# Edge stage of a graph network on one core: 1,050-column one-hots in place of 3,200-column ones, a block of 125 nodes cut in three

## The chip, the core and the metric

The kernel runs on one core of one Trainium2 chip. TensorE (PE) multiplies matrices into PSUM, VectorE (DVE), ScalarE (ACT) and GpSimd (POOL) work on tiles in SBUF, and SyncE (SP) issues most DMAs. Each engine runs its own instruction stream; the streams meet at semaphores. The metric is the device time of one execution in microseconds (us); lower is better.

## The reference, cut to what matters

```
x: (3125, 256), src, dst: (50000,) sorted by dst, edge_attr_64: (50000, 64)
x = layernorm(x + GCN(x, src, dst))                 # three graph convolutions
x = layernorm(x + GAT1(x, src, dst))                # attention over edges
x = layernorm(x + GIN(x, src, dst, edge_attr_64))   # agg = segment_sum(x[src] + mlp(edge_attr), dst)
x = layernorm(x + GAT2(x, src, dst))                # two attention layers
mlp(e) = relu(e @ ee_w1 + ee_b1) @ ee_w2 + ee_b2
```

All four layers use one graph. So the kernel first turns the edge list into tables that the later stages read: A, for each source node the count of edges to each destination (3125 x 3125, 16-bit, `a_dram`); M, a mask of the zeros of A (`m_dram`); the degree of each node; and `e_dram`, the sum over a node's incoming edges of relu(e @ ee_w1 + ee_b1). This edge stage is what the change rewrites.

## The kernel before, in words

`stage_windows` reads `dst`, finds for each of the 25 blocks of 125 destination nodes which pairs of edge tiles touch it, writes these windows to HBM and reads them back as a row that each engine loads into registers. A tile is 125 edges, a pair is 250; there are 200 pairs, sorted by destination. `stage_edges` then loops over the blocks, and inside over the pairs of the block's window. A pair that straddles two blocks is visited in both: 223 visits.

For one visit (all names as in the code):

- SP loads the pair's features `ea` (128 x 250, 125 KB) into one of two slots. A load waits for the landing of the one before it (`s_ea`), and for the split of the pair two before.
- ACT and DVE split the features into 16-bit high and low parts: `f_hilo` and `f_low` by ACT, the lower half of `f_hilo` by DVE.
- PE computes the edge MLP into the PSUM tile `mlp` (four matmuls of 256 columns). ACT takes its relu as `r_hi`, DVE the rest as `r_lo`.
- DVE builds, for each of the two tiles, `dst_hot` (125 edges x 125 destinations) and `src_hot` (125 edges x 25 groups of 128 sources): a 1 where an edge's id equals the column's.
- PE adds, for each tile, 25 products `src_hot[:, c]^T @ dst_hot` of 125 columns into seven PSUM banks: the 3125 x 125 counts of the block. Then four matmuls add `r_hi` and `r_lo` into `esum`, the block's feature sums and degrees.

At the end of a block ACT and DVE copy the seven banks to `a_out`, DVE builds the mask `m_out` of the block before (`masks`), POOL stores `a_out`, `e_out` and `m_out`, and PE clears the seven banks with zero matmuls once they have been copied. `xs`, the node features, is loaded by SP ahead of the first `ea`. The order on each engine is the order of the code; nothing plans it.

Of the kernel before, what the change touches and what calls it, by code (L numbers as in the profile page):

```python
# [12 lines left out]
F32 = mybir.dt.float32  # L13
F16 = mybir.dt.float16
BF16 = mybir.dt.bfloat16
I32 = mybir.dt.int32
ALU = mybir.AluOpType
# [14 lines left out]
CENTER = 1562  # L32
# [33 lines left out]
def stage_windows(nc, k, dst):  # L66
# [5 lines left out]
    with ExitStack() as ctx:  # L72
# [6 lines left out]
        ones = sb("ones_w", [H, NB], F32)  # L79
        blk_lo = sb("blk_lo", [NB, 1], F32)  # L80
        blk_hi = sb("blk_hi", [NB, 1], F32)
        pair_id = sb("pair_id", [NB, 2, H], F32)
        meets = sb("meets", [NB, 2, H], F32)
        cand = sb("cand", [NB, 2, 2, H], F32)
        lohi = sb("lohi", [NB, 2], F32)
        lohi_i = sb("lohi_i", [NB, 2], I32)
        s_in, s_tab, s_diag, s_row, s_win, s_out = (sem(x) for x in (
            "w_in", "w_tables", "w_diag", "w_rows", "w_windows", "w_out"))
        rows = k.ps[0:NB, 0, 0:4 * H].rearrange("p (s h) -> p s h", s=4)
        with nc.Block() as block:  # L90
            @block.sync
            def _(sp):
                sp.dma_start(pairs_i[:], dst.rearrange("(p a e) -> p a e", a=2, e=2 * P)).then_inc(s_in, 16)
                sp.wait_ge(s_win, 1)
                sp.dma_start(k.windows_dram, lohi_i[:]).then_inc(s_out, 16)
                sp.wait_ge(s_out, 16)
                sp.dma_start(k.windows[:, 0:2 * NB], k.windows_dram.rearrange("b s -> (b s)")[None, :]).then_inc(s_out, 16)
                sp.wait_ge(s_out, 32)

            @block.gpsimd  # L100
            def _(pool):

                pool.memset(k.src_iota[:], 9999.0)
                pool.drain()
                pool.iota(k.src_iota[:, :, 0:P], pattern=[[P, NB], [1, P]], base=-CENTER, channel_multiplier=0,
                          allow_small_or_imprecise_dtypes=True)
                pool.iota(k.dst_iota[:], pattern=[[1, P]], base=0, channel_multiplier=0,
                          allow_small_or_imprecise_dtypes=True)
                pool.iota(blk_lo[:], pattern=[[0, 1]], base=0, channel_multiplier=P,
                          allow_small_or_imprecise_dtypes=True)  # L110
                pool.iota(blk_hi[:], pattern=[[0, 1]], base=P, channel_multiplier=P,
                          allow_small_or_imprecise_dtypes=True)
                pool.iota(pair_id[:], pattern=[[1, 2], [2, H]], base=1, channel_multiplier=0,
                          allow_small_or_imprecise_dtypes=True)
# [7 lines left out]
            def _(dve):  # L122
                dve.memset(ones[:], 1.0)
                dve.memset(k.windows[:, 2 * NB:], 0)
# [10 lines left out]
                dve.drain().then_inc(s_diag, 1)  # L135
                dve.wait_ge(s_row, 1)
                dve.tensor_scalar(meets[:], rows[:, 2:4, :], blk_lo[:, 0:1], None, ALU.is_ge)
                dve.drain()
                dve.scalar_tensor_tensor(meets[:], rows[:, 0:2, :], blk_hi[:, 0:1], meets[:], ALU.is_lt, ALU.mult)
# [8 lines left out]
                dve.tensor_scalar(lohi[:, 0:1], lohi[:, 0:1], float(NPAIR), float(NPAIR - 1), ALU.add, ALU.min)  # L148
# [7 lines left out]
            def _(pe):  # L156
# [4 lines left out]
                mm.then_inc(s_row, 1)  # L161


def stage_edges(nc, k, srcT, dstT, eaT, ee_w1, ee_b1, x):

# [1627 lines left out]
```

## Time and profile before

| | us |
|---|---|
| median of 3 runs | 3477.24 (3476.72 to 3480.61) |
| the profiled execution, its own time | 3476.9 |
| its span in the trace | 3475.2 |
| PE busy | 3016.4 (87%) |
| DVE busy | 2525.6 (73%) |
| ACT busy | 1374.4 (40%) |
| POOL busy | 72.3 (2%) |

The span is what the trace covers; the 1.7 us around it are the start and end of the execution. Busy times are sums over stages that have different limits, so a stage has to be read by itself. The edge stage takes the first 28% of the span.

### The profile page before, as it was taken

To read this page: it belongs to the slowest core of one execution; us is meant where nothing else is said; L and a number is where in the kernel's file an instruction comes from. 1 tells how busy PE (TensorE), PEld (TensorE's weight loads), DVE (VectorE), ACT (ScalarE), POOL (GpSimd) and SP (SyncE) were. 2 spreads that over 40 slices of the span, in tenths; PEclk is the share of its full clock that TensorE was granted. 3 is DMA by queue.
4 is the path that set the end of the run, shared out by engine and by line. 5 is a ranking of instruction groups with operands and counts; after the bars stand their busy time and mean duration, and the time that the engine had idled before them with its cause. 6 is when DMAs were issued, how large, how long until landed. Compare 5 with 4: busy or idle time off the path is not lost. (4 is left out here: it accounts for less than half of the span.)

```text
span 3475.2 us, 70545 instructions
## 1 busy us (share of the span) xinstructions
PE 3016.4 (87%) x23266; PEld 2387.2 (69%) x23267; DVE 2525.6 (73%) x4932; ACT 1374.4 (40%) x2721; POOL 72.3 (2%) x91
## 2 busy tenths in 40 slices
PE   3999999999959999977889697999995899878885
PEld 3999998888836565645767465676663677656664
DVE  4999999999922222248998444777776899679995
ACT  1333333333310000015556212666664566545553
POOL 0000000000000000000000000100000000000000
PEclk9999999999979999988999898999997899989997
DMA  1112222232333333324331452100001542144311
GB/s 60 35 45 72 72 72 91 91 103 97 106 135 120 108 119 114 120 72 157 121 101 37 135 166 79 19 0 0 0 0 55 184 123 90 48 144 128 112 55 37
DMA packets 188113, 297.63 MB, mean 86 GB/s; under 512 B 27024, under 2 KB 166535, under 8 KB 188040
## 3 DMA queue, kind: packets, MB, share of 16 engines
q1 hardware_dynamic: 179640, 253.53, 23.7%
q0 software_dynamic: 8400, 43.21, 3.3%
q8 instruction: 36, 0.59, 0.1%
q14 instruction: 37, 0.30, 0.0%
HBM read 248.73 MB, written 47.96 MB: 85 GB/s over the span
## 5 line engine op out<-in xcount | busy, mean ns | idle before, releaser
L1267 PE MATMUL ps<-h_att,t_p 125*125 125x257 f32 x3750 | 858.3, 387 | 101.0 <-DVE t_p L1224 82.0
L1267 PEld LDWEIGHTS ps<-h_att,t_p 125*125 125x125 f32 x3750 | 687.6, 189 | 263.9 <-DVE t_p L1224 144.3
L445 PE MATMUL ps<-dst_hot,src_hot 125*128 125x125 f16 x11150 | 653.4, 218 | 1.0
L445 PEld LDWEIGHTS ps<-dst_hot,src_hot 125*128 125x128 f16 x11150 | 633.5, 97 | 15.6 <-DVE src_hot L335 12.5
L335 DVE TENSOR_SCALAR src_hot<-src_iota,src_f 125x3200 f16<-125x3200 f16 x446 | 466.8, 1047 | 0.0
L1121 ACT ACTIVATE t_e<-t_rrow,q 125x625 f32<-125x625 f32 x375 | 306.0, 816 | 345.7 <-DVE t_x L1212 338.6
L385 ACT ACTIVATE r_hi<-ps 125x512 f16<-125x512 f32 x223 | 134.7, 604 | 532.2 <-PE ps L427 532.2
L1224 DVE SCALAR_TENSOR_TENSOR t_p<-t_x,t_counts 125x625 f32<-125x625 f32 x375 | 302.1, 806 | 37.9 <-PE ps L1267 26.2
L1212 DVE TENSOR_TENSOR t_x<-t_e 125x625 f32<-125x625 f32 x375 | 301.2, 803 | 37.3 <-ACT t_e L1123 33.3
L660 PE MATMUL ps<-parts_a,a_ring 125*125 125x512 f16 x1250 | 282.6, 383 | 47.9 <-DMA g_bias<-in_L_gnn_b 47.9
L1123 ACT ACTIVATE t_e<-t_rrow,q_slope 125x625 f32<-125x625 f32 x375 | 300.6, 802 | 0.0
L727 DVE TENSOR_TENSOR g_z<-ps,g_z_lo 125x256 f32<-125x256 f32 x75 | 31.8, 424 | 334.3 <-ACT g_z_lo L695 334.3
L660 PEld LDWEIGHTS ps<-parts_a,a_ring 125*125 125x125 f16 x1250 | 172.3, 138 | 147.5 <-DMA g_bias<-in_L_gnn_b 48.6
L1150 DVE SCALAR_TENSOR_TENSOR m_qmax<-m_masks,q,m_qmax 125x625 f32<-125x625 bf16 x288 | 249.5, 866 | 2.7
L695 ACT ACTIVATE g_z_lo<-ps 125x256 f32<-125x256 f32 x75 | 28.7, 383 | 479.2 <-PE ps L662 479.2
L660 PE MATMUL ps<-parts_c,a_ring 125*125 125x512 f16 x625 | 140.9, 383 | 33.5 <-DMA gi_eps<-in_L_gnn_eps 33.5
L1415 PE MATMUL ps<-mw_hi,m_ut_hi 128*125 128x512 f16 x400 | 154.5, 386 | 12.2 <-ACT m_ut_hi L1495 12.0
L338 DVE SCALAR_TENSOR_TENSOR r_lo<-ps,r_hi 125x512 f16<-125x512 f32 x223 | 153.8, 690 | 0.2 <-ACT r_hi L385 0.2
L1495 ACT ACTIVATE m_ut<-ps,mw_cols 128x125 f32<-128x125 f32 x400 | 145.6, 499 | 21.1 <-PE ps L1406 21.1
L1415 PE MATMUL ps<-mw_lo,m_ut_hi 128*125 128x512 f16 x400 | 153.1, 383 | 0.0
L425 PE MATMUL ps<-w_hi_e,f_hilo 128*125 128x256 f16 x448 | 111.9, 274 | 44.6 <-DVE f_hilo L316 44.6
L660 PE MATMUL ps<-parts_b,a_ring 125*125 125x512 f16 x625 | 141.2, 383 | 6.0 <-DMA g_bias<-in_L_gnn_b 6.0
(237 smaller groups left out, 4042.6 us busy)
## 6 DMA issues: line engine op xcount, KB each, us to landing
a_ring<-a_dram SPq DMA_DIRECT2D x100, 781.2 KB, 4.4
m_masks<-m_dram SPq DMA_DIRECT2D x75, 781.2 KB, 6.2
t_counts<-a_dram SPq DMA_DIRECT2D x75, 781.2 KB, 4.6
ea<-in_eaT SPq DMA_DIRECT2D x224, 125.0 KB, 2.1
a_dram<-a_out POOLq DMA_DIRECT2D x25, 781.2 KB, 4.0
m_dram<-m_out POOLq DMA_DIRECT2D x25, 781.2 KB, 3.7
gi_staged<-in_L_gnn_w SPq DMA_DIRECT2D x10, 512.0 KB, 6.2
xs<-in_x SPq DMA_DIRECT2D x1, 3125.0 KB
```

The lines of the kernel that those rows point to most:

```text
L335: dve.tensor_scalar(src_hot[:, i], k.src_iota[0:P], src_f[:, bass.ds(j * 2 + i, 1)], None, ALU.is_equal).then_inc(s_hot, 1)
L338: dve.scalar_tensor_tensor(r_lo[:], mlp[:], 0.0, r_hi[:, :, 0:D], ALU.max, ALU.subtract).then_inc(s_rlo, 1)
L445: mm = pe.matmul(chunk(c), src_hot[:, i, c, :], dst_hot[:, i, :], start=False, stop=False, skip_group_check=True)
L660: pe.matmul(k.ps[0:P, bank, :], a_ring[0:P, i, c * P:(c + 1) * P], parts[:, c, :], start=(c == 0), stop=False)
L1121: act.activation(e[:, m, 0, :], rrow[:, 0].rearrange("p j n -> p (j n)"), ACT.Exp, bias=k.q[:, c:c + 1])
L1123: act.activation(e[:, m, 1, :], rrow[:, 1].rearrange("p j n -> p (j n)"), ACT.Exp, bias=k.q_slope[:, c:c + 1]).then_inc(s_e, 1)
L1150: dve.scalar_tensor_tensor(qmax[:], chunk(masks, c), k.q[:, c:c + 1], qmax[:], ALU.add, ALU.max).then_inc(s_max, 1)
L1212: dve.tensor_tensor(x[:, c % 2].rearrange("p j n -> p (j n)"), e[:, m, 0, :], e[:, m, 1, :], ALU.max).then_inc(s_x, 1)
L1224: dve.scalar_tensor_tensor(p[:, p_slot(c)], x[:, c % 2], 1.0, chunk(counts, c), ALU.min, ALU.mult).then_inc(s_p, 1)
L1267: mm = pe.matmul(k.ps[0:P, j, 0:D + 1], p[:, p_slot(c), j, :], k.h[:, c, :], start=(c == 0), stop=(c == NB - 1))
L1415: pe.matmul(ps_m[1][:, n, :], ut_hi[:, 0, c, :], part_w[:, c, n * 512:(n + 1) * 512], start=(c == 0 and part_w is w2_hi), stop=False, skip ...
L1495: act.activation(ut_hi[:, 0, c, :] if high else ut[:, l, c, :], ps_u[:, c // 4, c % 4, :], ACT.Relu, bias=cols[:, 2 * l + 1, c:c + 1], sca ...
```

## The change

Counts are now built the other way round. A source id is written as 125 * high + low. A table `low_hot` (125 edges x 400 tiles x 128, 16-bit) holds for every edge the one-hot of `low`; it is built once: tiles 0 to 199 by DVE at the end of `stage_windows` (20 instructions of ten tiles), 200 to 259 by POOL there, 260 to 399 by POOL at the start of `stage_edges`. In a visit DVE builds `marks` (125 edges x 25 x 42): a 1 where `high` and the destination both match, by one comparison of a 16-bit integer iota plus the sub-block's begin with a key 2600 * high + dst. PE loads `low_hot` of the tile as weights once and streams the 1,050 columns of `marks`, in matmuls of 504, 504 and 42 columns.

A block is cut into three sub-blocks of 42, 42 and 41 destinations, so there are 75 windows. Of the 50 new inner boundaries each falls inside a pair, so 50 pairs are visited once more: 273 visits. A sub-block fills three PSUM banks at fixed places, and alternate sub-blocks use alternate halves of PSUM (`h`). The first pair of a sub-block is a code path of its own (`visit(lo, True, ...)`): its matmuls overwrite instead of add, a zero matmul clears one bank, and behind it ACT and DVE copy out the sub-block before (`empty`). `r` is now one 32-bit tile by ACT, `dst_hot` (42 columns, 32-bit) multiplies it in two 32-bit matmuls of 257 columns. `a_out` and `e_out` have two sides. The degree is stored as a column of `e_dram` and read back as 3,125 single elements at the stage's end. `xs` is loaded from POOL's queue, and SP's loads wait for `s_table`, which POOL raises.

```diff
-                pool.memset(k.src_iota[:], 9999.0)
...
+                pool.wait_ge(s_low, 1)
+                for n in range(BY_DVE, FIRST_POOL):
+                    pool.tensor_scalar(k.low_hot[:, n, :], k.lo_iota[:], k.low[:, n:n + 1], None, ALU.is_equal)
...
+                def low_ones(first, end):
+
+                    for n in range(first, end):
+                        part = slice(n * LOT, (n + 1) * LOT)
+                        dve.tensor_tensor(k.low_hot[:, part, :], k.lo_iota[:].unsqueeze(1).to_broadcast([P, LOT, PAD]),
+                                          low16[:, part].unsqueeze(2).to_broadcast([P, LOT, PAD]), ALU.is_equal)
...
                 dve.drain().then_inc(s_win, 1)
+                low_ones(0, BY_DVE // LOT)
...
+        def pairs(eng, regs, s, visit, after_first):
...
+            lo, hi = window(eng, regs)
+            visit(lo, True, lambda: next_window(eng, regs, s + 1))
+            after_first()
+            with eng.Fori(lo + 1, hi) as j:
+                visit(j, False, lambda: None)
...
+                def load(j):
+                    t = sp.snap(done)
+                    sp.wait_ge(s_flo, t + 1)
+                    sp.wait_ge(s_fcopy, t + 1)
+                    sp.wait_ge(s_ea, t * 16 + 16)
+                    sp.dma_start(ea[:, bass.ds(t % 2, 1)].rearrange("p a e -> p (a e)"),
+                                 eaT[:, bass.ds(j * (2 * P), 2 * P)]).then_inc(s_ea, 16)
...
+                        sp.wait_ge(s_table, j + 1)
+                        load(j)
...
+                    sp.dma_start(k.deg[:], k.e_dram[:, :, D].rearrange("b p -> p b")).then_inc(s_deg, 16)
+                sp.wait_ge(s_deg, 16)
...
+                pool.dma_start(k.xs[:], x.rearrange("(b p) d -> p b d", p=P)).then_inc(s_x, 16)
+                pool.sem_inc(s_table, FIRST_POOL // 2)
+                for n in range(FIRST_POOL, 2 * NPAIR):
+                    hot = pool.tensor_scalar(k.low_hot[:, n, :], k.lo_iota[:], k.low[:, n:n + 1], None, ALU.is_equal)
...
+                    dve.tensor_copy(a_out[:, side, 2 * HALF, part * W:part * W + wide], k.ps[:, 3 * h + 2, 0:wide])
+                    dve.tensor_scalar(e_out[:, side, part], esum(h), 1.0 / SCALE, None, ALU.mult).then_inc(s_out_v, 1)
...
+                            dve.wait_ge(s_used[i], t + 1)
+                            dve.tensor_scalar(marks[:, i], k.t_iota[:].rearrange("p c w -> p (c w)"), begin, key[:, tile[i]],
+                                              ALU.add, ALU.is_equal).then_inc(s_marks, 1)
+
+                        marks_of(0)
+                        marks_of(1)
+                        dve.wait_ge(s_acc, t + 1)
                         for i in range(2):
...
+                            hot = dve.tensor_scalar(dst_hot[:, i, :], k.dst_iota[:], begin, k.dst_f[:, tile[i]], ALU.add,
+                                                    ALU.is_equal)
+                        hot.then_inc(s_hot, 1)
+                        load()
                         dve.reg_add(done, done, 1)
...
+                        low_features()
...
+                        act.activation(r[:, :, 0:D], mlp[:], ACT.Relu).then_inc(s_r, 1)
+                        load()
                         act.reg_add(done, done, 1)
...
+                        features()
...
+                            for m, (c, end) in enumerate(((0, HALF), (HALF, 2 * HALF), (2 * HALF, NB))):
+                                mm = pe.matmul(k.ps[:, 3 * h + m, 0:(end - c) * W], hot, marks[:, i, c * W:end * W],
+                                               start=(first and i == 0 and m < 2), stop=False, skip_group_check=True)
                             mm.then_inc(s_used[i], 1)
...
+                            mm = pe.matmul(esum(h), dst_hot[:, i, :], r[:, i, :], start=False, stop=False,
+                                           skip_group_check=True)
+                        mm.then_inc(s_acc, 1)
```

How this moves instructions is shown at three places. First PE, one visit inside a block's loop; before, a visit ran from the 25 products of each tile to the next pair's MLP (`L445` counts, `L451` and `L453` feature sums, `L425` and `L427` MLP):

```order
L445 MATMUL ps<-dst_hot,src_hot 128x125 [waits e_hot]
L445 MATMUL ps<-dst_hot,src_hot 128x125 x24
L443 REGISTER_ALU
L445 MATMUL ps<-dst_hot,src_hot 128x125 [waits e_hot]
L445 MATMUL ps<-dst_hot,src_hot 128x125 x24
L448 REGISTER_ALU
L449 REGISTER_ALU [waits e_rlo]
L451 MATMUL ps<-r_hi,sum_hot 125x257 [waits e_sumhot]
L453 MATMUL ps<-r_lo,sum_hot 125x256
```

Now PE starts with the pair's own MLP (`L539`, `L540`), and three matmuls a tile (`L552`) stand where 25 stood:

```order
L539 MATMUL ps<-w_hi_e,f_hilo 125x256 [waits e_flo,e_fcopy]
L540 MATMUL ps<-w_low_e,f_low 125x256
L539 MATMUL ps<-w_hi_e,f_hilo 125x256
L540 MATMUL ps<-w_low_e,f_low 125x256
L549 ISA
L552 ISA [waits e_marks]
L552 MATMUL ps<-marks,low_hot 128x504 x2
L552 MATMUL ps<-marks,low_hot 128x42
L549 REGISTER_ALU
L552 ISA [waits e_marks]
L559 MATMUL ps<-r_e,dst_hot 42x257 [waits e_r,e_hot]
L559 MATMUL ps<-r_e,dst_hot 42x257
```

The 50 count matmuls of a visit become six, and the four feature sums become two of 32 bits. Second DVE, the first visit of a sub-block of the new kernel with what follows it (`L434` builds `marks`, `L441` `dst_hot`, `L413` is the low half of the next pair's features, `L421` and `L422` copy out the sub-block before):

```order
L434 TENSOR_SCALAR marks<-t_iota,begin,key 125x1050
L434 ISA [waits e_used1]
L434 TENSOR_SCALAR marks<-t_iota,begin,key 125x1050
L441 REGISTER_ALU [waits e_acc]
L441 TENSOR_SCALAR dst_hot<-dst_iota,begin,dst_f 125x42
L441 REGISTER_ALU
L441 TENSOR_SCALAR dst_hot<-dst_iota,begin,dst_f 125x42
L260 TENSOR_LOAD windows x2
L413 ISA [waits e_fhi]
L413 SCALAR_TENSOR_TENSOR f_hilo<-ea,f_hilo 64x250
L421 CAST a_out<-ps 128x42 [waits e_free]
L422 TENSOR_SCALAR e_out<-ps 42x257
```

The two copies out now stand between the next pair's features and its `marks`, 75 times, in place of a longer copy at each of 25 blocks' ends. Third POOL's queue at the head of the new edge stage, where the stage before had only the stores:

```order
L347 DMA xs<-in_x 125x25x256
L350 TENSOR_SCALAR low_hot<-lo_iota,low 125x128 x140
L358 DMA a_dram<-a_out 128x3125 [waits e_out_a,e_out_v]
L360 DMA e_dram<-e_out 42x2x257
L361 DMA e_dram<-e_out 41x257
L366 DMA m_dram<-m_out 128x3125 [waits e_store,e_masks]
```

The load of `xs` and 140 table instructions are ahead of the first block's store in this queue.

## Rows read from the trace of the kernel before

**Rows 1.** Busy time by stretch (window, length, engines busy with counts, PE clock, DMA).
```profile
55.82:954.40 898.58, 867.59 (x13113) 824.91 (x13113) 861.80 (x1706) 308.84 (x718) 50.67 (x71) 1.00 0.24 77
954.40:975.39 20.99, 0.07 (x1) 0.00 (x0) 2.77 (x5) 1.87 (x2) 2.15 (x4) 0.57 0.31 120
```

**Rows 2.** Timeline of one visit (start, length, engine, line, operation, idle before).
```profile
303.51 2.93 PE L445 MATMUL ps<-dst_hot,src_hot 125*128 125x125 f16 x50
303.70 0.60 ACT L385 ACTIVATE r_hi<-ps 125x512 f16<-125x512 f32 x1 [2.46 <-PE ps L427]
...
305.20 0.42 DVE L316 SCALAR_TENSOR_TENSOR f_hilo<-ea,f_hilo 64x250 f16<-64x250 f16 x1
...
307.16 2.93 PE L445 MATMUL ps<-dst_hot,src_hot 125*128 125x125 f16 x50
```

**Rows 3.** Groups by line and shape, first 1,150 us (busy us, mean ns).
```profile
L335 DVE TENSOR_SCALAR src_hot<-src_iota,src_f 125x3200 f16<-125x3200 f16 x446 | 466.8, 1047 | 0.0
...
L334 DVE TENSOR_SCALAR dst_hot<-dst_blk,dst_f 125x125 f16<-125x125 f16 x446 | 114.4, 257 | 15.9 <-issue 1.2 <-PE ps L445 1.2
...
L341 DVE TENSOR_SCALAR sum_hot<-dst_hot 125x250 f16<-125x250 f16 x223 | 48.9, 219 | 0.0
...
L394 ACT CAST a_out<-ps 128x1000 f16<-128x1000 f32 x50 | 47.2, 995 | 58.3 <-DVEq L325 56.3 <-PE ps L453 2.0
...
L324 DVE TENSOR_SCALAR m_out<-a_out 128x3125 bf16<-128x3125 f16 x25 | 24.5, 979 | 9.1 <-issue 6.4 <-POOLq L283 2.7
...
L355 DVE TENSOR_SCALAR e_out<-ps 125x256 f32<-125x256 f32 x25 | 10.3, 414 | 0.0
...
L531 DVE SCALAR_TENSOR_TENSOR parts_a<-parts_a,first_g 125x1280 f16<-125x1280 f16 x5 | 7.4, 1487 | 0.0
```

**Rows 4.** Timeline of PE in later stages: 16-bit and 32-bit matmuls.
```profile
1004.60 5.56 PE L660 MATMUL ps<-parts_a,a_ring 125*125 125x512 f16 x25
...
1505.69 1.03 PE L679 MATMUL ps<-g_w,g_zt 128*125 128x256 f32 x4
```

**Rows 5.** Timeline of SP's queue, from start to third feature load.
```profile
14.34 0.26 SPq L95 DMA_DIRECT2D windows_dram<-lohi_i  x1
...
19.18 0.28 SPq L237 DMA_DIRECT2D ids_i<-in_srcT  x1
...
24.75 23.09 SPq L256 DMA_DIRECT2D ea<-in_eaT  x1
...
54.40 0.39 SPq L256 DMA_DIRECT2D ea<-in_eaT  x1
...
56.76 0.35 SPq L256 DMA_DIRECT2D ea<-in_eaT  x1
```

**Rows 6.** All 224 feature loads of L256, issue to landing.
```profile
DMA to landing us min/median/max: 2.0/2.1/29.4
```

**Rows 7.** The one feature load issued between 284 and 287, beside a store.
```profile
ea<-in_eaT SPq DMA_DIRECT2D x1, 125.0 KB, 3.8
```

**Rows 8.** DMA queue from 24 to 54 us, node features loading (packets, MB, share).
```profile
q1 hardware_dynamic: 3340, 3.38, 34.2%
```

**Rows 9.** DMA queue from 1970.2 to 1971.3 us, loads of single 4-byte elements.
```profile
q1 hardware_dynamic: 1964, 0.01, 98.8%
```

**Rows 10.** POOL: its largest operation, and its store's issue (ns min/median/max).
```profile
L1344 POOL TENSOR_TENSOR loops<-loops,ident x1: 5637/5637/5637, 2174.0 to 2174.0; 125x3125 f16<-125x3125 f16 x1
...
L276 POOL DMA_DIRECT2D e_dram<-e_out x25: 549/869/1134, 213.6 to 960.5; - x25
```

**Rows 11.** Register loads of a window on DVE's sequencer (ns min/median/max).
```profile
L213 DVEq TENSOR_LOAD <-windows x52: 300/307/558, 28.2 to 937.7; - x52
```

**Rows 12.** Timeline of the stage's end.
```profile
954.39 1.89 ACT L394 CAST a_out<-ps 128x1000 f16<-128x1000 f32 x2 [2.34 <-DVEq L325]
...
959.93 0.53 POOL L275 DMA_DIRECT2D a_dram<-a_out  x1 [4.46 <-issue]
...
975.39 0.83 SPq L556 DMA_DIRECT2D a_ring<-a_dram  x2
```

More of the change, by code:

```diff
@@ L16 @@
 I32 = mybir.dt.int32
+U16 = mybir.dt.uint16
 ALU = mybir.AluOpType
@@ L232, in dram, with earlier, sub_blocks @@
             return t[b] if isinstance(b, int) else t[bass.ds(b, 1)].rearrange("a p n -> (a p) n")
+        def pairs(eng, regs, s, visit, after_first):
[4 more added lines that the diff above has]
+                visit(j, False, lambda: None)
+        def earlier(s, h, part, b, side):
+            return (s - 1, 1 - h, (part - 1) % SUBS, b if part else b - 1, side if part else 1 - side)
+        def sub_blocks(eng, body):
+            for s in range(SUBS):
+                body(s, s % 2, s, 0, 0, "low")
+            for half, first, end in (("low", 0, FIRST_HIGH // 2), ("high", FIRST_HIGH // 2, NB // 2)):
+                with eng.Fori(first, end) as it:
+                    for n in range(2 * SUBS):
+                        body(it * (2 * SUBS) + (SUBS + n), (SUBS + n) % 2, n % SUBS, it * 2 + (1 + n // SUBS),
+                             (1 + n // SUBS) % 2, half)
         with nc.Block() as block:
@@ L382, in body, with visit @@
+                def body(s, h, part, b, side, half):
+                    def visit(j, first, load):
                         t = act.snap(done)
[L383 to L385 removed]
+                        act.wait_ge(s_acc, t + 1)
+                        act.wait_ge(s_mlp, t + 2)
+                        act.activation(r[:, :, 0:D], mlp[:], ACT.Relu).then_inc(s_r, 1)
+                        load()
@@ L397, in _, with after_first @@
-                high_features(act.snap(done))
-                body(0, first=True)
-                with act.Fori(1, NB) as b:
-                    body(b)
+                        features()
+                    def after_first():
+                        if not (isinstance(s, int) and s == 0):
+                            empty(*earlier(s, h, part, b, side))
+                    pairs(act, regs, s, visit, after_first)
+                features()
+                sub_blocks(act, body)
+                t = act.snap(done)
@@ L431, in _, with body, visit @@
-                with pe.Fori(0, NB) as b:
-                    lo, hi = window(pe, regs, b)
-                    for bank in range(7):
-                        if bank == 0 or bank == 2:
-                            pe.wait_ge(s_out_a, b * 2 + (1 + bank // 2))
-                        if bank == 4 or bank == 6:
-                            pe.wait_ge(s_out_v, b * 2 + (bank // 2 - 1))
-                        pe.matmul(k.ps[:, bank, :], zero[:, 0:128], zero[:], start=True, stop=True,
-                                  skip_group_check=True)
-                    with pe.Fori(lo, hi) as j:
+                def body(s, h, part, b, side, half):
+                    def visit(j, first, load):
```

381 lines of the change are left out of this document (200 added, 181 removed).

## The prediction

> **What bounds the kernel now.** I read the busy times by stretch first. The edge loop lasts 898.6 us, from the first MLP matmul to the last, and in it PE is busy 867.6 and DVE 861.8 [rows 1]: both are full, and ACT (308.8) and POOL are not. The timeline of one visit says the same: from the start of one set of 50 count matmuls to the next is 307.16 - 303.51 = 3.65 us, of which the counts take 2.93 [rows 2]. So 223 visits make 814 us, and the 85 left are 24 block ends of some 3.4 us (copy out, mask, clear) with the first and last visit. Then the queue of SP: the features of a pair land 2.1 us after their issue [rows 6], and hidden under 3.65 that costs nothing today. When nothing but the landing holds the next load, the distance between issues is 56.76 - 54.40 = 2.36 us [rows 5]. This row will matter. Ahead of the loop stand 55.8 us of setup, most of it the first feature load, stuck behind the node features for 29.4 us [rows 5, 6]; behind it a tail of 21.0 [rows 1]. The other 2,499.8 us of the span (3475.2 - 975.39) are stages that the change leaves as they are.
>
> **The loop, visit by visit.** PE: 512 columns of 16 bits take (5.56 - 0.38)/24 = 0.216 us, so 1,050 columns take 0.443 and two tiles 0.89; the MLP's four times 256 columns 0.43. A 32-bit matmul is two records a call, each (1.03 - 0.38)/3 = 0.217 us for 256 columns [rows 4], so two calls of 257 take 0.87. PE's sum is 2.19 us in place of 3.65.
>
> DVE: between 125 and 3,200 columns a comparison grows by 0.257 ns an element (1047 and 257 ns); 250 columns with a constant in place of a pointer take 219, so a pointer is worth about 70 ns [rows 3]. `marks` with 1,050 columns and two pointers comes to 0.57 us, 0.48 when pipelined; two are 0.95. Two `dst_hot` are about 0.5, the low features 0.42 [rows 2]. Sum 1.87 us. The price of `marks` is not in the trace, since no operation there reads 16-bit integers: its lower bound is this slope, its upper one element a cycle, as 1,280 elements in 1,487 ns [rows 3], or 1.25 us. I take the lower, because its nearest rows, 16-bit comparisons with a pointer, run there. By itself: the Trainium skill's Vector Engine (DVE) Microarchitecture Reference, section 5.1, asks only that all types have two bytes, and would put it there too; no row here shows it.
>
> SP: still one load in flight, so no visit can be shorter than 2.36 us on average: 273 x 2.36 = **644 us**. I expect this chain to end last, ahead of PE's 598 and DVE's 511.
>
> On top of it:
> - Stores. A load beside a block's stores lands after 3.8 us instead of 2.1 [rows 6, 7]. The three stores of a block touch one to two loads, 2.6 us a block, and SP has no slack left to hide it: **64 us**. Bounds: 0 (hidden by the one pair of run-ahead) and 130.
> - The turn of a sub-block. PE no longer waits for the copies, since the halves of PSUM alternate. But DVE's copies (0.41 for the sums [rows 3], less than that for 42 counts) now stand ahead of the next `marks`: about 0.55 us, half of it hidden under PE's slack of 0.17 a visit; 75 x 0.28 = **21**. The mask (0.98 [rows 3]) 25 times, half hidden: **12**. ACT's copy (1.0 [rows 3]) fits between two relus, 1.2 us of work in a period of 2.4; without that cover it costs 75. Register loads (two of 0.3 us [rows 11]) lie beside queued matmuls and the load in flight; loop branches and the clearing matmul **9**.
>
> The loop comes to 644 + 64 + 21 + 12 + 9 = **750 us**, against 898.6.
>
> **Setup.** The last step of the windows' arithmetic ends before 14.34 [rows 5]; some 16 more small operations of 0.2 to 0.4 us (219 and 414 ns [rows 3]) fall partly into waits, an estimated 3 us; then DVE writes its half of the table, 20 x 1.49 = 29.8 [rows 3], beside the round trip of the windows through HBM. The stage ends near 47 instead of 19.18. The first load was issued 5.6 us into the edge stage; now it isn't queued behind the node features, which took a third of the DMA engines [rows 8], and should land after 2 to 3 us. So 47 + 5.6 + 2.5 + 1.7 for the split = 56.8, and I add 1 for the shared engines: **58**. POOL's 60 table tiles: its own rows give 5,637 ns for 3,125 elements [rows 10], so 0.23 us for 128 and some start; I take 0.35, at most 1. They end by then.
>
> One row speaks against this cover. A store's issue on POOL takes 549 ns at best and 869 in the middle [rows 10]; I read the long ones as 0.3 us of waiting beside DVE's comparisons. My sum leaves that out, since DVE has half a microsecond free in each visit; it is a rival below.
>
> The second bound: SP's first load waits for a count that POOL raises behind its `xs` DMA. If POOL is held as SP was held (23.09 us [rows 5]), the setup grows by that much.
>
> **Tail.** The last block's store went out at 959.93, 5.5 us after the last matmul, because the mask's store before it was in flight [rows 12]; with two sides it goes about 3.7 earlier. Added is the read of 3,125 single elements. 1,964 such loads kept the 16 DMA engines 98.8% busy for 1.1 us [rows 9], 8.9 ns each. The node features have the same shape, 125 by 25 runs, and used 34% of the engines [rows 8], five of 16; so 625 x 8.9 ns = 5.6 us and 2.0 to land [rows 6], **7.6**. Bounds: 4 with all engines; 30 if an element costs what a run of 1 KB did (29.4 us [rows 6] for 3,125). The tail: 21.0 - 3.7 + 7.6 + 1 for the hand-over to SP = **26**.
>
> **Sum.** 58 + 750 + 26 = 834 in place of 975.4: 141 us less. Against the profiled execution (3476.9, 0.3 under the median of 3477.24) that gives 3336. A measurement of this kernel tells some 0.2%, 7 us, from no change.
>
> **The rivals.**
> - *The loads alone set the pace.* Stores and turns vanish in the run-ahead of one pair. For it: PE (2.19) and DVE (1.87) are below 2.36. Against it: loads stay strictly one after another. The loop is about 644 + 20 = 664, the time 3250.
> - *The hand-overs add up.* `mlp`, `r`, `f_hilo`, `dst_hot` and each `marks` have one buffer, and the low features, `marks`, `dst_hot` follow each other on DVE while PE waits for the last; MLP, relu, split and feature sums form a ring over four engines. From the landing: split 0.9, two `marks` to 1.9, `dst_hot` 2.4, feature sums 3.3, next MLP 3.3, against 3.3 that the loads allow. There is no slack, so each late hop shows. With 2.75 us a visit the loop is 751 + 64 + 42 = 857, the time 3443.
> - *GpSimd and DVE hold each other.* If each of POOL's 60 and 140 table tiles holds a DVE instruction for its 0.35 us, and nothing hides it, that is 21 us in the setup and 49 in the loop: 3406. For it: the 0.3 us of [rows 10]; against it: DVE's free time. By itself: the Trainium skill's page SBUF — State Buffer, "Who interferes with whom", says that GpSimd shares a port pair with a DVE instruction that has two SBUF inputs or runs in a two-port mode, and that the second to come waits for the whole of the first; by it all 70 us are due where DVE has no slack. The row agrees with its direction.
> - *The integer one-hot runs at one element a cycle* (1.25 us). DVE then needs 2.3 + 0.5 + 0.42 = 3.2 us a visit, 874 us, and 65 for copies and masks: the loop is 940, the time 3526. The point where it decides: the time is as before when the loop takes 891, 3.0 us a visit with the 65; that is a `marks` of 1.15 us.
> - *A turn costs what a block's end costs now* (3.4 us). 75 of them are 255 instead of 42: the loop 963, time 3549. Against it: that price is the wait for copying seven banks, and the new turn copies behind one visit.
> - *The change doesn't shorten the chain at all.* Not possible by the rows: 44 of the 50 count matmuls go, and both full engines lose work.
>
> **How the numbers follow.** Forecast (3300 to 3390) 0.44; loads alone, near 3250, 0.14; hand-overs, near 3443, 0.22; GpSimd and DVE, near 3406, 0.08; one element a cycle 0.05; turns 0.04; something else, of either sign, 0.03. The predicted time is 3336. The range takes in the forecast, the upper part of the first rival and most of the second, with the setup's and the tail's upper bounds: 3262 to 3450. Faster are the first four, 0.88; slower are one element a cycle, the turns and part of the rest, 0.10; the same 0.02.
>
> **What would show it.** In the changed profile: SP waits mostly for the landing of `ea`, not for DVE; ACT's split of the features waits for the DMA; the distance of visits in the first sub-block (24 visits, nothing stored) is 2.36 to 2.5 us; `marks` is near 0.57 us; PE is busy some 80% of the loop; its granted clock stays near 1.00 of 2.4 GHz, as in the loop before; in the tail, where PE idles, it was 0.57, near the lower level of 1.2 [rows 1]. The first MLP matmul stands near 58 and the next stage starts near 834. Wrong: visits of 2.7 us and more in that first sub-block with SP waiting for the split (hand-overs), `marks` over 1 us, a first load that waits tens of microseconds for POOL, or a degree load of 30 us.

## The result, and the profile after

The changed kernel takes 3423.89 us (median of four runs, 3420.70 to 3425.32) where the kernel before took 3477.72 in the same set: a ratio of 0.9842, 95% interval 0.9830 to 0.9854. That is 54 us faster; the prediction was 141. By stretch of the profiled execution (columns as in [rows 1]; the third is the edge loop, the fourth the tail, the fifth all later stages):

```profile
0.00:69.93 69.93, 1.61 (x8) 1.34 (x9) 39.49 (x56) 0.02 (x2) 62.02 (x73) 1.00 0.03 9
69.93:84.42 14.49, 0.00 (x1) 0.03 (x1) 5.66 (x14) 1.99 (x3) 13.73 (x17) 1.00 0.33 72
84.42:899.51 815.09, 720.47 (x3897) 353.98 (x3897) 577.73 (x1537) 401.08 (x893) 140.54 (x221) 1.00 0.31 97
899.51:919.62 20.11, 0.00 (x1) 0.00 (x0) 1.50 (x3) 1.00 (x1) 2.29 (x4) 0.58 0.32 87
919.62:3423.70 2504.08, 2149.13 (x10145) 1564.41 (x10145) 1651.85 (x3185) 1062.06 (x1998) 12.16 (x4) 0.94 0.28 89
```

The windows stage (to 69.93) and the head of the edge stage make a setup of 84.4 us where 58 was predicted, the loop is 815 where 750 was, the tail 20.1 where 26 was. The later stages took 4.3 us more than before; but from the last visit's first MLP matmul to the end it is 2527.4 us here and 2523.2 to 2527.3 in the runs below, none of which edits the later stages, so I read nothing into it. The granted clock in the loop is 1.00, the level of 2.4 GHz, as before, and PE is busy 88% of it.

One steady visit, in the timeline (answers to [rows 2]):

```profile
424.82 0.32 PE L539 MATMUL ps<-w_hi_e,f_hilo 128*125 128x256 f16 x1
...
425.21 0.27 PE L540 MATMUL ps<-w_low_e,f_low 97*125 97x256 f16 x1
...
425.32 1.06 PE L552 MATMUL ps<-marks,low_hot 125*128 125x504 f16 x6
...
426.31 1.06 PE L559 MATMUL ps<-r_e,dst_hot 125*42 125x257 f32 x4
...
427.31 0.13 PEld L539 LDWEIGHTS ps<-w_hi_e,f_hilo 128*125 128x125 f16 x1 [0.41 <-issue]
427.31 0.32 PE L539 MATMUL ps<-w_hi_e,f_hilo 128*125 128x256 f16 x1
```

From MLP to MLP are 427.31 - 424.82 = 2.49 us: MLP 0.50, counts 0.99, sums 1.00, and PE waits for nobody. The prediction had 0.43 + 0.89 + 0.87 = 2.19 from the same columns at the same rate. Most of what it left out stands at two hand-overs: some 0.1 us where TensorE goes from the 128-column weights of the counts (`low_hot`) to the 42-column weights of the sums (`dst_hot`), and as much where it goes back to 125 columns, with 0.03 and 0.05 more at the matmul behind each. The last two lines show the second: the MLP's weights are not loaded while the sums run, PEld (the loading of weights) stands idle for 0.41. These 0.1 us are no wait for another engine: the step from the last count matmul to the first sum is 0.11 in visits whose relu had ended 0.2 us before, and in those whose relu had ended 0.7 before; the step from the last sum to the next MLP is 0.31 here, with the split ready some 0.3 us ahead, and with two slots (below), where it is ready 1 us ahead. Nor do they come with every change of kind: from MLP to counts nothing is lost (425.32 - 425.21 = 0.11, as between two MLP matmuls), and in the edge loop of the kernel before, where all weights have 125 or 128 columns, sums, MLP and counts follow each other at 0.11:

```profile
306.61 0.27 PE L453 MATMUL ps<-r_lo,sum_hot 125*125 125x256 f16 x1
306.71 0.27 PE L425 MATMUL ps<-w_hi_e,f_hilo 128*125 128x256 f16 x1
...
307.05 0.27 PE L427 MATMUL ps<-w_low_e,f_low 97*125 97x256 f16 x1
307.16 0.22 PE L445 MATMUL ps<-dst_hot,src_hot 125*128 125x125 f16 x1
...
1506.56 1.68 PE L660 MATMUL ps<-parts_a,a_ring 125*125 125x512 f16 x7
```

The last line, from a later stage, is a 16-bit matmul behind the four 32-bit ones of [rows 4], 1506.56 - 1505.69 = 0.87 = 4 x 0.217 later: the 32 bits alone lose nothing either. What is left is the change of the weights' width; no run varies that alone, so it is the likely cause and not a shown one.

The queue of SP says who is late (waited for: us in total, times, longest):

```profile
SPq L321 <- ACT f_low L477: 251.2, 224, 3.2
SPq L322 <- DVE f_hilo L413: 93.6, 237, 1.3
SPq L323 <- DMA ea<-in_eaT: 48.8, 51, 5.5
```

SP waits 345 us for the split of the features and 49 for a landing. The prediction's test for itself was the reverse.

### The profile page after: what moved, and what is told of

Its sections match the earlier page's. It is cut to its first block and busy times, and to the rows that moved or that the text cites. A ratio compares the mean times of both kernels' runs of the same rounds, so it can differ in the third digit from the quotient of the medians.

```text
span 3423.7 us, 54830 instructions
## 1 busy us (share of the span) xinstructions
PE 2871.2 (84%) x14050; PEld 1919.8 (56%) x14051; DVE 2276.2 (66%) x4794; ACT 1466.1 (43%) x2896; POOL 230.7 (7%) x318
## 5 line engine op out<-in xcount | busy, mean ns | idle before, releaser
L552 PE MATMUL ps<-marks,low_hot 125*128 125x504 f16 (+1 forms) x1638 | 297.7, 316 | 50.4 <-DVE marks L434 50.1
L559 PE MATMUL ps<-r_e,dst_hot 125*42 125x257 f32 x1092 | 291.9, 390 | 33.4 <-issue 33.2
L496 ACT ACTIVATE r_e<-ps 125x512 f32<-125x512 f32 x273 | 163.4, 599 | 355.8 <-PE ps L540 355.8
L434 DVE TENSOR_SCALAR marks<-t_iota,begin,key 125x1050 f16<-125x1050 uint16 x546 | 280.5, 556 | 25.0 <-issue 9.4
L413 DVE SCALAR_TENSOR_TENSOR f_hilo<-ea,f_hilo 64x250 f16<-64x250 f16 x274 | 116.1, 424 | 213.8 <-ACT f_hilo L476 211.2
L770 PEld LDWEIGHTS ps<-parts_a,a_ring 125*125 125x125 f16 x1250 | 172.6, 138 | 146.5 <-DMA g_bias<-in_L_gnn_b 47.6
L552 PEld LDWEIGHTS ps<-marks,low_hot 125*128 x1638 | 127.7, 98 | 183.2 <-issue 78.2
L539 PE MATMUL ps<-w_hi_e,f_hilo 128*125 128x256 f16 x546 | 149.8, 299 | 87.1 <-DVE f_hilo L413 87.0
L559 PEld LDWEIGHTS ps<-r_e,dst_hot 125*42 125x42 f32 x1092 | 108.2, 119 | 154.2 <-issue 59.2
L539 PEld LDWEIGHTS ps<-w_hi_e,f_hilo 128*125 128x125 f16 x546 | 74.5, 136 | 199.8 <-issue 101.9
```

Source lines behind the costliest of these rows:

```text
L434: dve.tensor_scalar(marks[:, i], k.t_iota[:].rearrange("p c w -> p (c w)"), begin, key[:, tile[i]], ALU.add, ALU.is_equal).then_inc(s_mark ...
L496: act.activation(r[:, :, 0:D], mlp[:], ACT.Relu).then_inc(s_r, 1)
L539: pe.matmul(mlp[:, i], f_hilo[:, i, :], w_hi[:], start=True, stop=False, skip_group_check=True)
L552: mm = pe.matmul(k.ps[:, 3 * h + m, 0:(end - c) * W], hot, marks[:, i, c * W:end * W], start=(first and i == 0 and m < 2), stop=False, ski ...
L559: mm = pe.matmul(esum(h), dst_hot[:, i, :], r[:, i, :], start=False, stop=False, skip_group_check=True)
L770: pe.matmul(k.ps[0:P, bank, :], a_ring[0:P, i, c * P:(c + 1) * P], parts[:, c, :], start=(c == 0), stop=False)
```

## The experiments

Each is one execution unless said otherwise, and compared by its span with the 3423.7 of the changed kernel; the kernel before took 3476 to 3482 us beside them. Since the stretch behind the last visit differs by up to 4 us without an edit, the distance from the first to the last visit is given beside the span; it is 811.9 us in the changed kernel. The distance of visits is taken from the first MLP matmul of one visit to that of the next, from the fourth sub-block on: "first" is the first visit of a sub-block, "second" the one behind it (three numbers: in the first, second and third sub-block of a block), "later" all others. Of the changed kernel: first 3.25, second 2.86 / 4.01 / 3.05, later 2.51.

**No feature loads.** All loads but two, ahead of the loop, are left out; SP raises their count itself.

```diff
+                for n in range(2):
+                    sp.dma_start(ea[:, n], eaT[:, n * 2 * P:(n + 1) * 2 * P]).then_inc(s_pre, 16)
+                sp.wait_ge(s_pre, 32)
...
-                    sp.dma_start(ea[:, bass.ds(t % 2, 1)].rearrange("p a e -> p (a e)"),
-                                 eaT[:, bass.ds(j * (2 * P), 2 * P)]).then_inc(s_ea, 16)
+                    sp.sem_inc(s_ea, 16)
```

> Left out: all feature loads but two, which stand ahead of the loop; SP raises the count of landed loads itself. The prediction's theory, that one load in flight sets the pace of the visits: they fall from 2.5 to TensorE's 2.2 us, 300 x 0.3 = 80 us less, about 3340. Rival, that TensorE's own work with its hand-overs sets the pace and SP only waits for the split: the visits stay at 2.5, and only the first five, which wait for landings beside the node features, get shorter: 15 to 20 us less, about 3405.

Measured: span 3401.9. First 3.23, second 2.86 / 4.02 / 3.05, later 2.51: to 0.02 us the visits of the changed kernel. Of the 22 us, 4.4 went ahead of the first matmul (at 80.0), 13.2 from first to last visit, nearly all of it in the slow first ones, and the rest behind the loop. SP now waits for the split alone:

```profile
SPq L321 <- ACT f_low L480: 423.4, 267, 3.3
SPq L322 <- DVE f_hilo L416: 106.6, 269, 1.3
```

So neither the single load in flight nor a load beside a store costs the changed loop anything.

**Two slots for the split features, and the split ahead of the relu.**

```diff
-        f_hilo = sb("f_hilo", [128, 2, P], F16)
+        f_hilo = sb("f_hilo", [128, 2, 2 * P], F16)
...
                         t = act.snap(done)
+                        features(t + 1)
                         act.wait_ge(s_acc, t + 1)
-                        act.wait_ge(s_mlp, t + 2)
+                        act.wait_ge(s_mlp, t + 3)
                         act.activation(r[:, :, 0:D], mlp[:], ACT.Relu).then_inc(s_r, 1)
```

> The split features get a second slot, and ACT splits the next pair ahead of this pair's relu, so that the split no longer waits for the MLP that reads the slot. If a ring over two visits (MLP, relu, split, low features, marks, feature sums, MLP after next: 5.1 us) sets the pace, the visits fall from 2.5 to 2.36 (the load) or 2.3: 40 to 60 us less, 3365 to 3385. If TensorE's own work and its hand-overs set the pace, a steady visit stays at 2.5 and only turns gain, where the split came late behind ACT's register loads: 0 to 25 us less, 3400 to 3424. The relu may come later behind a split that waits for its load; then the visits grow.

Measured: span 3369.0, 55 less, 52 of it from first to last visit (759.5). Inside the first sub-block the visits were 2.48 to 2.68 (mean 2.58) and are now 2.48 one like the other; first 3.00, second 2.58 / 3.33 / 2.59. The gain is the size of the ring theory's, but not at its place: a steady visit does not go below 2.48, and 0.25 to 0.7 went from each visit of a turn. TensorE sets the visit, the split comes late at turns.

**16-bit feature sums, on top of the two slots.**

```diff
-        dst_hot = sb("dst_hot", [P, 2, W], F32)
+        dst_hot = sb("dst_hot", [P, 2, W], F16)
...
-        r = sb("r_e", [P, 2, D + 1], F32)
+        r = sb("r_e", [P, 2, D + 1], F16)
```

> On top of the kernel with two slots for the split features: the one-hot of the feature sums and the features after the relu are 16-bit, so TensorE's two feature sums cost 0.22 us a call-pair instead of 0.87. If TensorE's own work sets a steady visit (2.48 us, of which 1.0 the sums), the visit falls until the single load in flight holds it, to 2.36 us, and the turns gain too since TensorE has slack for them: 20 to 75 us less than with two slots alone (3370.7), so 3295 to 3350. If the hand-overs among ACT, DVE and TensorE set it, the visit stays near 2.48 and the time near 3370.

Measured: 3332.2, span 3330.5, 38.5 less than with two slots alone. The visits of the first sub-block fall from 2.48 to 2.30. DVE's `dst_hot` (309 ns for 311) and ACT's relu (588 for 594) take what they took, so less work on TensorE alone shortens the visit: it was the bound. The hand-overs stay with 16 bits: the two sums have 257 columns, 0.108 us each, and the next MLP starts 0.34 behind the first of them:

```profile
113.98 0.40 PE L558 MATMUL ps<-r_e,dst_hot 125*42 125x257 f16 x2
114.32 0.32 PE L538 MATMUL ps<-w_hi_e,f_hilo 128*125 128x256 f16 x1
```

Now SP waits for landings (184.8 us, against 48.8 above), so the load that the prediction took for the bound is next behind TensorE.

**Register loads behind the work.**

```diff
-                        load()
                         pe.wait_ge(s_hot, t + 1)
...
                         mm.then_inc(s_acc, 1)
+                        load()
```

(and the same on ACT, behind `features()`).

> Only one thing differs from the changed kernel: the register loads of the next window stand behind the feature sums on TensorE and behind the split on ACT, no longer ahead of them. If they cost what the waits put down to issue show in first visits (33 us at TensorE's sums, 19 at ACT's split), 75 turns lose 25 to 50 us: 3375 to 3400. If, as the prediction has it, they lie beside queued matmuls and the load in flight, nothing changes: 3424 (3 more on a chip on which the kernel before takes 3480.7). They could also only move the stall to the next MLP: then 3424 as well, with the wait there.

Measured: 3372.8, span 3371.2, 52 less, 49 of it from first to last visit (762.9). First 2.85, second 2.68 / 3.67 / 2.78: each first visit is 0.40 shorter and each second one some 0.27, 75 x 0.40 + 74 x 0.27 = 50: the upper end of what was expected. On PE the two loads stood between the count matmuls and the sums. The run moved ACT's too and doesn't part the two shares. The loads on PE's sequencer in the changed kernel (ns min/median/max), and PE's waits there:

```profile
L260 PEldq TENSOR_LOAD <-windows x152: 295/300/722, 77.4 to 894.3; - x152
```

```profile
PE ps L559 <- issue: 33.2, 69, 0.8
PE ps L552 <- DVE marks L434: 50.1, 73, 1.4
```

The first line of the second view, 0.48 us before the sums, 69 times, is gone in this run.

**DVE's copies ahead of the low features.**

```diff
                         hot.then_inc(s_hot, 1)
+                        if first and not (isinstance(s, int) and s == 0):
+                            empty(*earlier(s, h, part, b, side))
                         load()
```

> Only one thing differs from the changed kernel: DVE's two copies of a finished sub-block stand behind dst_hot and ahead of the low features, in the time in which DVE waits for ACT's split, and no longer ahead of the second visit's marks. If the second visit is long (2.86 to 4.0 instead of 2.49) because marks comes late behind the copies (0.61 us) and the mask (0.98), it falls by some 0.4 and the mask's 1.0 a block stays: 25 to 35 us less, 3390 to 3400. If the second visit is long for another reason, the first visit takes the copies' 0.6 instead and nothing is won: 3424.

Measured: 3390.6, span 3389.0, 35 less, 31 of it from first to last visit (780.4). Second 2.50 / 3.43 / 2.53, first 3.26 as before: `marks` was late behind the copies. PE's wait for it, in the same view:

```profile
PE ps L552 <- DVE marks L434: 21.2, 34, 0.9
```

The 0.9 that is left in each block's second sub-block is the mask, which stands ahead of `marks` there. In the changed kernel:

```profile
233.71 0.98 DVE L406 TENSOR_SCALAR m_out<-a_out 128x3125 bf16<-128x3125 f16 x1
...
234.60 1.01 DVE L434 TENSOR_SCALAR marks<-t_iota,begin,key 125x1050 f16<-125x1050 uint16 x2
...
235.31 1.08 PE L552 MATMUL ps<-marks,low_hot 125*128 125x504 f16 x6 [1.33 <-DVE marks L434]
```

**Node features loaded in the windows stage.**

```diff
+            @block.scalar
+            def _(act):
+                act.wait_ge(s_ids, 32)
+                act.dma_start(k.xs[:], x.rearrange("(b p) d -> p b d", p=P)).then_inc(k.s_x, 16)
...
-                pool.dma_start(k.xs[:], x.rearrange("(b p) d -> p b d", p=P)).then_inc(s_x, 16)
```

> The load of the node features goes out in the windows stage on ACT's queue, while the tables are written, and is waited for at the end of the edge stage. If the first feature load is late because it flows beside the node features (8 us for the first, five visits of 5 to 7 us), its landing falls from 8.5 to about 2.2 us, GpSimd's issue of 4 us no longer stands ahead of SP's first count, and the first four visits take 2.5 us each: 10 us less ahead of the first matmul, some 15 behind it, so about 3399. If those visits are slow for another reason (GpSimd's tiles, TensorE's clock), only the 10 us ahead of the first matmul go: 3414.

Measured: 3404.0, span 3402.4, 21 less. First matmul at 79.2 for 84.4, half of the expected 10 us; from first to last visit 798.3 for 811.9. In the changed kernel the first four visits took 6.80, 6.75, 6.39 and 4.97 us, here 4.33, 2.49, 2.70 and 2.49. The head of the changed edge stage, and the transfers from 70 to 109 us (KB each, us to landing), show the cause:

```profile
70.65 4.02 POOL L347 DMA_DIRECT2D xs<-in_x  x1 [1.03 <-POOLq L100]
...
74.66 8.95 SPq L323 DMA_DIRECT2D ea<-in_eaT  x2
...
83.15 0.41 ACT L476 ACTIVATE f_hilo<-ea 128x250 f16 x1 [11.94 <-DMA ea<-in_eaT]
```

```profile
xs<-in_x POOLq DMA_DIRECT2D x1, 3125.0 KB, 37.0
ea<-in_eaT SPq DMA_DIRECT2D x6, 125.0 KB, 6.3
```

and the same in this run:

```profile
70.46 1.20 SPq L312 DMA_DIRECT2D w_in_e<-in_L_gnn_ee_w  x2
...
75.20 18.91 SPq L327 DMA_DIRECT2D ea<-in_eaT  x8
...
77.85 0.41 ACT L479 ACTIVATE f_hilo<-ea 128x250 f16 x1 [6.10 <-DMA ea<-in_eaT]
```

The first load is split 8.5 us after its issue in the changed kernel and 2.7 here; while `xs` flows, a load takes 6.3 in place of 2.1 [rows 6]. GpSimd's issue of 4.0 us, whose end at 74.67 looks like what lets the load go, holds nothing: in both kernels the load goes out 4.7 us after the stage's start (69.93 and 70.46), and SP waits for nobody until then. That is most of the half that did not come.

**GpSimd's 60 early tiles moved into the loop.**

```diff
-BY_DVE, FIRST_POOL = 200, 260
+BY_DVE, FIRST_POOL = 200, 200
```

> GpSimd writes no table tile before the edge stage; its 60 early tiles move into the loop, so it has 200 there. If GpSimd's 60 tiles hold the setup, the first MLP matmul moves from 84.4 to 59 us (DVE's 20 lots end at 44.4 and become the last), the loop stays within 5 us of 815, and the time is about 3399. If the setup was held by something else (the node features at the head of GpSimd's queue), it stays near 80 and the time near 3420. If GpSimd and DVE hold each other in the loop, the 60 tiles more cost the loop their time back, up to 0.68 x 60 = 41 us, and the time is 3420 to 3440.

Measured: 3402.8, span 3401.2, 22.5 less. First matmul at 58.9: near the prediction's 58, but by other terms, since the windows stage ends at 44.1 for 47 and the first load lands after 8.9 us for 2.5. The distance from first to last visit is 5 us longer (817.2): one start visit has 1.7 of it (4.51 for 2.84), and two more visits behind a mask, in which the granted clock fell to 0.5, have 3 (5.5 us for 4.0; there are three such visits here and one in the changed kernel). Steady visits of the first sub-block, with tiles beside all of them, stay at 2.58; with two slots they were 2.48 beside tiles and behind them. GpSimd's tiles cost a visit nothing.

**GpSimd's tiles before DVE's lots.**

```diff
+                hot.then_inc(s_tab, 1)
...
+                dve.wait_ge(s_tab, 2)
                 low_ones(0, BY_DVE // LOT)
```

> Only one thing differs from the changed kernel: DVE starts its 20 lots of the table when GpSimd has written its 60 tiles, so the two no longer write side by side. If DVE's lots hold GpSimd (beside them a tile took 2.70 us, without them 0.65), the 60 tiles take 60 x 0.59 = 36 us from 10.8 to 47 in place of 59, DVE's lots follow until 47 + 20 x 1.49 = 77, and the first MLP matmul stands 7 us later than 84.4, at 92: time 3431. If GpSimd's first tiles are slow by themselves, it still ends at 69.6, DVE at 99, the first matmul stands at 114 and the time is 3453.

Measured: 3432.5, span 3430.9, the first matmul at 89.9. Groups by line of the changed kernel, first from 15.4 to 44.4 us (both engines write), then from 44.5 to 69.9 (GpSimd alone):

```profile
L137 POOL TENSOR_SCALAR low_hot<-lo_iota,low 125x128 f16<-125x128 f16 x11 | 29.6, 2703 | 0.0
L146 DVE TENSOR_TENSOR low_hot<-lo_iota,src_low 125x1280 f16<-125x1280 f16 x20 | 29.0, 1524 | 0.1
```

```profile
L137 POOL TENSOR_SCALAR low_hot<-lo_iota,low 125x128 f16<-125x128 f16 x44 | 27.7, 646 | 0.0
```

and of this kernel, from 0 to 80 us:

```profile
L137 POOL TENSOR_SCALAR low_hot<-lo_iota,low 125x128 f16<-125x128 f16 x60 | 35.7, 611 | 7.0 <-DVEq L183 7.0
L147 DVE TENSOR_TENSOR low_hot<-lo_iota,src_low 125x1280 f16<-125x1280 f16 x20 | 28.1, 1483 | 31.2 <-POOL low_hot L137 31.2
```

Beside DVE's lots a tile takes 2.70 us, without them 0.6: GpSimd got 11 tiles done in 29 us. DVE loses 40 ns a lot.

**All five edits, and what then ends last.** Table late, node features early, two slots, TensorE's register loads last, copies first.

> Together: GpSimd's early tiles moved into the loop, the node features' load in the windows stage, two slots with the split ahead of the relu, TensorE's register loads behind the feature sums, DVE's copies ahead of the low features. If the causes are apart from each other, the first MLP matmul stands at 54 us (the DVE's tables end at 44, then 5.6 for the first load's issue, 2.2 for its landing, 1.7 for the split), and the loop takes 759 - 16 for the first visits, and 25 to 40 less at the turns: 705 to 720, then 21 and 2504: about 3290. If they share one cause, some of it comes only once: up to 3330.

Measured: 3316.4, span 3314.8. First matmul at 52.6, 737.8 from first to last visit where the expectation had 705 to 720 for the loop: the edits win in part the same time at the turns. First 3.09, second 2.60 / 2.75 / 2.60.

The mask in two halves, on top:

```diff
-                        if part == 1 and not isinstance(b, int):
-                            masks(b - 1, 1 - side)
+                        if part >= 1 and not isinstance(b, int):
+                            masks(b - 1, 1 - side, part - 1)
```

> As the run with all five edits (3316.4), and DVE's mask of a block (0.98 us, after the first visit of the block's second sub-block) is made in two halves, one after the first visit of the second and one of the third sub-block. If the mask still shows where it stands (first visit of the second sub-block 3.36 instead of 2.95, second visit 2.75 instead of 2.60: some 0.55 us a block), half a mask fits better into the slack of DVE, which has 0.6 us a visit: 5 to 10 us less, 3306 to 3311. If the slack is used up by the copies, nothing changes: 3316.

Measured: 3315.3, span 3313.7: nothing that one run can tell. With the 16-bit sums as well:

> As the run with all five edits and the mask in halves, and the one-hot of the feature sums and the features after the relu are 16-bit as well. If TensorE's own work sets the visits once the turns are mended, it gains what the 16-bit sums gained on two slots alone (3370.7 to 3332.2, 38 us), 3265 to 3275, and the load in flight holds the rest; if the turns, or SP's register loads between two loads, hold it, 10 us or less: 3296 to 3306.

Measured: 3290.13 (median of four, 3285.28 to 3291.15), 0.9453 of the kernel before, interval 0.9437 to 0.9468: the best of the versions, 25 us below the halves alone, between the two expectations. Taking the loads out of the last two versions (as in the first experiment) shows what is in the way there:

> As the run with all five edits (3316.4), with all feature loads but two left out, as in the run without loads before. The changed kernel's steady visits didn't notice the loads. If TensorE's own work still sets the visits with all five edits, nothing changes: within 8 us of 3316, and the first visit of a block's second sub-block stays at 3.36. If the prediction's term, a load that lands late beside a block's stores, has only now come to the path, that visit falls to 2.95 and 24 x 0.4 to 0.8 = 10 to 20 us go: 3296 to 3306.

Measured: 3311.7, span 3310.1, 4.7 less. The first visit of a block's second sub-block falls from 3.36 to 2.97, but its second visit grows from 2.75 to 3.02, and most of it comes back.

> As the run with all five edits, the mask in halves and 16-bit sums (3290.1), with all feature loads but two left out. If the single load in flight is what holds the visits once TensorE has less to do (visits of 2.18 to 2.36, first visits of 3.0 to 3.8), the visits fall to TensorE's 1.8 to DVE's 1.9 us: 40 to 100 us less, 3190 to 3250. If DVE and the hand-overs hold them, within 15 us of 3290.

Measured: 3241.8, span 3240.2, 47.6 less, with later visits of 2.22 for 2.36 and first ones of 2.98 for 3.29. With 32-bit sums TensorE covers the loads; with 16-bit sums the loads hold the loop. Some of the 47.6 us come by way of the clock: its mean granted share is 0.98 over 700 us of the loop with the loads, where TensorE waits, and 1.00 without, an estimate of at most 0.02 x 700 = 14 us. The visits do not fall to the expected 1.8 to 1.9 but stop at 2.2. From 65 to 105 us, within the first sub-block, DVE is busy 37.73 of 40 us (the third of the pairs), so DVE, predicted at 1.87, is the likely next bound:

```profile
65.00:105.00 40.00, 36.35 (x218) 18.13 (x216) 37.73 (x91) 23.07 (x55) 40.00 (x55) 1.00 0.00 0
```

## Why the prediction was wrong, point by point

The sign was right, and 3423.9 lies within the range; the time was 88 us too low, with the loop 65 over its forecast, the setup 26, the later stages 4, and the tail 6 under. The step that failed is "I expect this chain to end last, ahead of PE's 598 and DVE's 511". Term by term:

- **The base of a visit.** Loads, 273 x 2.36 = 644, should bound it, with PE at 2.19. PE's term was mis-sized: 2.49, 273 x 2.49 = 680. The columns were counted rightly, and the hand-overs to and from the sums were counted at nothing. With PE at 2.49 the load at 2.36 is covered. Cost: 36 us.
- **Stores, 64 us.** Measured at nothing: without loads the turns stay the same. A late load is hidden, as the prediction itself had it for the kernel before; with all five edits it shows (3.36 for 2.97), and its removal still won only 4.7 us.
- **Turns, 21 + 12 + 9 = 42 us.** Measured: 75 x (3.25 - 2.49) + 74 x (3.31 - 2.49) = 118. That register loads "lie beside queued matmuls" fell: moving them took 49 us of the loop. Moving the copies took 31, where their cost was put at 21. The mask makes the second visit 4.01 where its neighbours are 2.86 and 3.05: 24 x 1.05 = 25, twice the 12, nothing of it hidden. Stores and turns together, 118 for a predicted 106, came out nearly right by two errors of opposite sign. With 14 us of slow first visits, 680 + 118 + 14 = 812 is the measured distance from first to last MLP.
- **Setup, 58 us.** Measured 84.4. Two steps fell. "They end by then", of POOL's 60 tiles: the stage ended at 69.9, not 47, 23 us. The first load "should land after 2 to 3 us": 8.5, since it only left the queue of `xs`, not its company, 6 us. The second bound, SP waiting for POOL, did not come: POOL's issue took 4.0 us, and SP was not held. The transfer of `xs` also slowed the first four visits by 14 us, which no term had.
- **Tail, 26 us.** Measured 20.1. The last block's store went out 1.8 us after the last matmul, 3.7 earlier than before, as predicted. The degree load, issued at 910.92, and the hand-over behind it end at 919.62, 8.7 us where 7.6 + 1 was predicted, but that is luck: SP's wait for the load ends at 916.1, 5.2 us after its issue, and the stage ends when GpSimd's queue has drained. That drain took 6.2 us in the kernel before and 8.2 here, beside the load; so the load's 8.6, put behind a tail that had this hand-over in it already, added some 2. Whether the load makes the drain longer, no run here shows.

```profile
901.32 0.54 POOL L358 DMA_DIRECT2D a_dram<-a_out  x1 [9.76 <-ACT a_out L486]
...
910.92 0.35 SPq L342 DMA_DIRECT2D deg<-e_dram  x1
919.62 0.35 SPq L666 DMA_DIRECT2D a_ring<-a_dram  x1
```

The drains before and after and SP's step behind its wait, as lines of their sources (ns, start in us), and SP's wait from 899 to 921 us of the changed kernel:

```profile
L234 POOLq DRAIN  x1: 6187/6187/6187, 969.0 to 969.0; - x1
L304 POOLq DRAIN  x1: 8237/8237/8237, 911.1 to 911.1; - x1
L304 SPq COMPARE_BRANCH  x1: 38/38/38, 916.1 to 916.1; - x1
```

```profile
SPq L304 <- DMA deg<-e_dram: 4.8, 1, 4.8
```

- **`marks`, 0.57 us.** Right, by the group's row from 168 to 890 us:

```profile
L434 DVE TENSOR_SCALAR marks<-t_iota,begin,key 125x1050 f16<-125x1050 uint16 x486 | 247.6, 552 | 23.4 <-issue 9.4 <-PE ps L552 0.3
```

The rival of one element a cycle is out, and so is the one of turns at 3.4 us.

Of the rivals, *the hand-overs add up* was nearest in time (3443), but its ring over four engines isn't what bounds: with a second slot the steady visit stays at 2.48. At the turns the ring did cost: the second slot took 52 us. The hand-overs that add up in a steady visit are those inside TensorE. *GpSimd and DVE hold each other* was real and had the wrong victim: it charged DVE for GpSimd's tiles, and GpSimd paid. In the loop a `marks` beside tiles took 593 ns (mean from 84 to 168 us) for 552, 54 x 0.04 = 2 us; in the setup DVE's lots held GpSimd for 23 us, 59 us of tiles for 36. The Trainium skill's SBUF — State Buffer, "Who interferes with whom", says that a DVE instruction with two SBUF inputs shares a port pair with a GpSimd instruction that reads SBUF, and that whichever comes second is blocked until the first has finished. The trace agrees for the lots, which have two SBUF inputs, in direction and not in size: a tile took 2.70 us for 0.59, an estimate of 2.1 us of waiting, or 1.4 lots of 1.52 where the rule asks for one at most, and DVE lost 40 ns a lot, where waiting for 11 whole tiles of 0.59 would be 0.32 us a lot.

## What to carry to other kernels

When a change removes most of an engine's work, size the visits that are left with their hand-overs, and not only from the rate inside one kind; a 0.3 us error decided which chain ended last here. The rows of the kernel before could not have given it, since no hand-over of its edge loop went to weights as narrow as 42 columns: where the new kernel has a shape that no row has, its term needs a bound, as `marks` had one. A serial term is priced by what it adds to the wait that ends last: a load beside a drain that was there before costs little. A stall that a chain has in its own queue costs nothing while another engine is slower, so a term like the stores' belongs in the sum only for the chain that bounds. A transfer or a side job that is moved to another queue still shares the DMA engines or the SBUF with what it was moved away from; look at what runs beside it, and start it where nothing waits.

## What the runs showed of the hardware

- Each change from 128-column weights to the 42-column weights of the sums cost 0.09 to 0.10 us in the loop, and each change back to 125 columns 0.09 (272 times), with 0.41 us in which no weights were loaded; with 16-bit sums both were 0.10. Between weights of 125 and 128 columns a change cost 0.01 or less.
- A register load takes 0.30 us on PE's sequencer; with two of them between the counts and the sums, TensorE stood 0.48 us ahead of the sums, 69 times.
- A GpSimd comparison of 125 x 128 16-bit elements takes 0.59 us, and 2.70 beside DVE's two-input comparisons.
- A GpSimd issue of a 3,125 KB load took 4.0 us; beside that load 125 KB took 6.3 us to land in place of 2.1.
- In one visit of the changed kernel, behind 1.28 us in which TensorE waited for `marks`, the granted clock was 0.52 (near the level of 1.2 GHz) from 285.0 to 288.5, and the visit took 5.49 us; the other visits behind a mask took 4.0.
- GpSimd's drain at the end of the edge stage took 6.2 us before and 8.2 now, while no engine was busy.
